# Both gates of a feature block as a 2x2 block product over two token halves with seven products

### What is the reference?

```python
left = gelu(x @ Wl + bl)                          # 2048 x 2560
u = causal_conv4(x @ Wr + br) + conv_b            # 2048 x 2560
r = sigmoid(u @ Wa + ba)                          # Wa, Wi: 2560 x 2560
i = sigmoid(u @ Wi + bi)
log_a = -8 * softplus(-lam) * r
a = exp(log_a)
beta = sqrt(maximum(1 - exp(2 * log_a), 1e-12))
h_t = a_t * h_(t-1) + beta_t * i_t * u_t          # scan over the tokens
out = (left * h) @ Wo + bo
```

### What does the change do?

Block 0 is computed as before. For blocks 1 to 19 the reduction is cut into two halves of 10 blocks of `u`, and the two gates and the two token halves form the 2x2 output. Seven products of 20 matmuls take the place of four products of 40. Four of the seven take a sum of `u` blocks on the moving side, four a sum of weights on the stationary side. Sums of `u` (40 operations of 1024 columns) are built once, sums of weights (four operations of 1280 columns) for each block. The outputs `left * h` of blocks 0 to 18 no longer stay in SBUF, since the sums of `u` lie there: they go to DRAM (`s_g`) and come back for the output product. One sum overwrites half of `u` for blocks 0 to 9; a copy of it goes to DRAM (`s_u`) first and comes back block by block.

```diff
+def gate_order():
+    out = [(1, P1), (1, P5), (1, P2)]
+    for n in range(1, KH - 1):
+        m = n + 1
+        out += [(n, P6), (m, P1), (n, P7), (m, P5), (n, P3), (n, P4)]
+        if m < KH - 1:
+            out.append((m, P2))
+    n = KH - 1
+    return out + [(n, P6), (n, P2), (n, P7), (n, P3), (n, P4)]
...
 def wino_order():
-    out = [(0, P1), (0, P2), (0, P5)]
+    out = [(0, P1), (0, P5), (0, P2)]
...
# GpSimd: weights of a block, then the stored outputs
     for b in range(2, KH):
-        po.wait_ge(S.gt_mm, 4 * (b - 1))
+        po.wait_ge(S.gt_mm, gate_done(b - 2, P4) if b > 2 else 4)
+        if b > 2:
+            po.wait_ge(S.g_sum, 4 * (b - 2))
         po.dma_start(out=M.wgt[b % 2][:], in_=M.WG[b]).then_inc(S.wg_in[b % 2], 16)
...
+    po.wait_ge(S.g_st[1], 16 * 13)
+    po.wait_ge(S.g_out, 2 * KH)
+    load_gat(1, 0, 12, S.gb_in)
+    for c in range(12, 19):
+        po.dma_start(out=M.gat[1][c], in_=M.s_g[rows(c), half(1)]).then_inc(S.gb_in, 16)
...
# TensorE
+    def gate_product(n, p):
...
+        if p == P1:
+            pe.wait_ge(S.wg_in[n % 2], 16 * (n // 2 + 1))
+            if n > 2:
+                pe.wait_ge(S.g_c21, n - 2)
...
+        elif p == P5:
+            pe.wait_ge(S.g_sum, 4 * (n - 1) + 1)
+            if n > 1:
+                pe.wait_ge(S.g_c11, n - 1)
...
+        for c in range(10):
+            for q in range(2):
...
+                mm = pe.matmul(slot[:, k:k + 512], left[:, o + c * 128:o + (c + 1) * 128], right,
+                               start=(fresh and c == 0), stop=(c == 9), skip_group_check=not fresh)
...
     pe.wait_ge(S.g_out, 40)
+    pe.wait_ge(S.gb_in, 128)
...
# ScalarE, block n
+        a.wait_ge(S.gt_mm, gate_done(n, P2))
+        a.wait_ge(S.g_out, 2 * n)
+        a.activation(out=M.gi[1][:], in_=M.pr[wino_slot(n, P2)][:], func=AF.Tanh, ...).then_inc(S.g_c11, 1)
+        a.wait_ge(S.g_c22, n)
+        a.activation(out=M.gr[0][:], in_=M.gr[0][:], func=AF.Tanh, ...).then_inc(S.g_r, 1)
+        exps(n, 0)
+        take_p5(m)
+        root(2 * n)
+        step(a.activation(out=misc(M, 12), in_=misc(M, ZERO), func=AF.Tanh))
+        a.wait_ge(S.gt_mm, gate_done(n, P3))
+        a.activation(out=M.gi[0][:], in_=M.pr[wino_slot(n, P3)][:], func=AF.Tanh, ...).then_inc(S.g_c12, 1)
+        copy_p1(m)
+        a.wait_ge(S.gt_mm, gate_done(n, P4))
+        a.activation(out=M.gr[1][:], in_=M.pr[wino_slot(n, P4)][:], func=AF.Tanh, ...).then_inc(S.g_c21, 1)
+        exps(n, 1)
+        root(2 * n + 1)
...
# VectorE, block n
+        times_beta(n - 1, 1, k)
+        v.wait_ge(S.gt_mm, gate_done(n, P6))
+        v.tensor_tensor(M.pr[wino_slot(n, P3)][:], M.pr[wino_slot(n, P6)][:], M.gr[0][:],
+                        ALU.add).then_inc(S.g_seed, 1)
+        scan(n - 1, 1)
+        sum_w(m, 0)
+        sum_w(m, 1)
+        v.wait_ge(S.gt_mm, gate_done(n, P7))
+        v.tensor_tensor(M.gr[0][:], M.pr[wino_slot(n, P7)][:], M.gr[0][:], ALU.add).then_inc(S.g_c22, 1)
+        sum_w(m, 2)
+        k = drive(n, 1)
+        one_minus(2 * n)
+        sum_w(m, 3)
+        j = drive(n, 0)
+        times_beta(n, 0, j)
+        scan(n, 0)
+        one_minus(2 * n + 1)
```

More of the change, by code:

```diff
@@ L103, with gate_done, wo_slot @@
 WINO = wino_order()
+def gate_order():
[7 more added lines that the diff above has]
+    return out + [(n, P6), (n, P2), (n, P7), (n, P3), (n, P4)]
+GATE = gate_order()
+def gate_done(n, p):
+    return 4 + GATE.index((n, p)) + 1
+def wo_slot(n):
+    return 3 - (n % 8) // 2
 def wino_done(n, p):
@@ L183, in allocate @@
     hi = [174, 176, 178, 196, 198, 200, 202, 146]
[L184 to L190, removed]
+    M.gat_all = [at("gatA", KH * 1024, BF16, 64), at("gatB", 12 * 1024, BF16, 104)]
+    M.gat = [[M.gat_all[0][:, 1024 * c:1024 * c + 1024] for c in range(KH)],
+             [M.gat_all[1][:, 1024 * c:1024 * c + 1024] if c < 12 else
+              at("gatB%d" % c, 1024, BF16, hi[c - 12])[:] for c in range(KH)]]
+    M.tu1 = at("tu1", 10240, BF16, 64)
+    M.tu2 = at("tu2", 10240, BF16, 84)
+    M.tu4 = at("tu4", 10240, BF16, 104)
+    M.gs = [at("gs%d" % (i + 1), 1280, BF16, 174 + 2.5 * i) for i in range(4)]
+    M.lg = [at("lg%d" % i, 1024, BF16, 142 + 2 * i) for i in range(3)]
+    M.u12 = [at("u12_%d" % i, 1024, BF16, 128 + 2 * i) for i in range(2)]
+    M.gr = [at("gr%d" % i, 1024, F32, kb) for i, kb in enumerate((184, 196))]
+    M.gi = [at("gi%d" % i, 1024, F32, kb) for i, kb in enumerate((188, 192))]
+    M.ga = at("ga", 1024, F32, 200)
+    M.ge = at("ge", 1024, F32, 124)
     M.wo0 = [at("wo0%d" % i, 5120, BF16, kb) for i, kb in enumerate((132, 164))]
@@ L232, in allocate @@
     S.consts = sem("consts")
-    S.sp_exp = sem("sp_exp")
-    S.sp_add = sem("sp_add")
-    S.sp_ln = sem("sp_ln")
+    S.vec_act = sem("vec_act")
+    S.vec_dve = sem("vec_dve")
     S.vec_ok = sem("vec_ok")
@@ L275, in allocate @@
     S.wg_in = sems("wg_in", 2)
-    S.lf_in = sems("lf_in", 2)
+    S.lf_in = sems("lf_in", 3)
     S.gt_mm = sem("gt_mm")
     S.gt_ev = sem("gt_ev")
+    S.g_c11 = sem("g_c11")
+    S.g_p5 = sem("g_p5")
+    S.g_c12 = sem("g_c12")
+    S.g_seed = sem("g_seed")
+    S.g_cp = sem("g_cp")
+    S.g_c22 = sem("g_c22")
+    S.g_c21 = sem("g_c21")
+    S.g_r = sem("g_r")
+    S.g_ti = sem("g_ti")
+    S.g_tu = sem("g_tu")
+    S.g_sum = sem("g_sum")
+    S.g_ga = sem("g_ga")
+    S.u_st = sem("u_st")
+    S.u12_in = sems("u12_in", 2)
+    S.g_st = sems("g_st", 3)
+    S.ga_in = sems("ga_in", 2)
+    S.gb_in = sem("gb_in")
     S.g_exp = sem("g_exp")
@@ L289, in allocate @@
     S.wo_ev = sem("wo_ev")
-    S.wr_in = sems("wr_in", 14)
+    S.wr_in = sems("wr_in", 7)
     S.tw = sem("tw")
@@ L395, in sync_program @@
         turn_xq(0, j)
+    for b in range(10):
+        sp.wait_ge(S.cv_done, b + 1)
+        sp.dma_start(out=M.s_u[rows(b), :], in_=M.u[b][:, half(0)]).then_inc(S.u_st, 16)
     for b in range(KH):
@@ L399, in sync_program, with load_left, load_u12 @@
         sp.dma_start(out=M.s_left[rows(b), :], in_=M.lst[b % 2][:]).then_inc(S.lf_st[b % 2], 16)
-    def load_left(b):
-        if b < 2:
+    def load_left(t):
+        b, kh = divmod(t, 2)
+        if t == 0:
             for i in (0, 1):
                 sp.wait_ge(S.lf_st[i], 8 * KH)
-            sp.wait_ge(S.pr_mm, proj_done(36))
             for g in (0, 1):
                 sp.wait_ge(S.wt_st[g], 256)
[L408 to L414, removed]
+        if t >= 3:
+            sp.wait_ge(S.g_st[t % 3], 16 * (t // 3))
+        sp.dma_start(out=M.lg[t % 3][:], in_=M.s_left[rows(b), half(kh)]).then_inc(S.lf_in[t % 3], 16)
+    def load_u12(b):
+        if b == 1:
+            sp.wait_ge(S.u_st, 160)
+            sp.wait_ge(S.pr_mm, proj_done(36))
+        if b >= 3:
+            sp.wait_ge(S.g_ti, 2 * (b - 2) + 1)
+        sp.dma_start(out=M.u12[b % 2][:], in_=M.s_u[rows(b), :]).then_inc(S.u12_in[b % 2], 16)
+    for t in range(3):
+        load_left(t)
+    load_u12(1)
+    for t in range(38):
+        b, kh = divmod(t, 2)
+        sp.wait_ge(S.g_out, t + 1)
+        sp.dma_start(out=M.s_g[rows(b), half(kh)], in_=M.lg[t % 3][:]).then_inc(S.g_st[t % 3], 16)
+        if kh == 0 and b + 2 < 10:
+            load_u12(b + 2)
+        if t + 3 < 40:
+            load_left(t + 3)
+    for i in range(3):
+        sp.wait_ge(S.g_st[i], 16 * len(range(i, 38, 3)))
     def load_xs(n):
@@ L517, in gpsimd_program, with load_gat @@
     for b in range(2, KH):
-        po.wait_ge(S.gt_mm, 4 * (b - 1))
+        po.wait_ge(S.gt_mm, gate_done(b - 2, P4) if b > 2 else 4)
+        if b > 2:
+            po.wait_ge(S.g_sum, 4 * (b - 2))
         po.dma_start(out=M.wgt[b % 2][:], in_=M.WG[b]).then_inc(S.wg_in[b % 2], 16)
-    for i in (0, 1):
-        po.wait_ge(S.gt_mm, 4 * (19 + i))
-        po.dma_start(out=M.wo0[i][:], in_=M.WO[0][:, i * 5120:(i + 1) * 5120]).then_inc(S.wo0_in[i], 16)
+    def load_gat(kh, lo, hi, sem):
+        src = M.s_g[lo * 128:hi * 128, half(kh)].rearrange("(c p) t -> p c t", p=128)
+        out = M.gat_all[kh][:, lo * 1024:hi * 1024].rearrange("p (c t) -> p c t", t=1024)
+        po.dma_start(out=out, in_=src).then_inc(sem, 16)
+    po.wait_ge(S.gt_mm, gate_done(18, P4))
+    po.wait_ge(S.g_sum, 4 * 18)
+    po.dma_start(out=M.wo0[0][:], in_=M.WO[0][:, 0:5120]).then_inc(S.wo0_in[0], 16)
+    for i in range(3):
+        po.wait_ge(S.g_st[i], 16 * len(range(i, 36, 3)))
+    load_gat(0, 0, 10, S.ga_in[0])
+    po.wait_ge(S.gt_mm, gate_done(19, P6))
+    po.wait_ge(S.g_st[0], 16 * 13)
+    load_gat(0, 10, 19, S.ga_in[1])
+    po.wait_ge(S.gt_mm, gate_done(19, P4))
+    po.dma_start(out=M.wo0[1][:], in_=M.WO[0][:, 5120:10240]).then_inc(S.wo0_in[1], 16)
+    po.wait_ge(S.g_st[1], 16 * 13)
[3 more added lines that the diff above has]
+        po.dma_start(out=M.gat[1][c], in_=M.s_g[rows(c), half(1)]).then_inc(S.gb_in, 16)
     def load_wr(c):
         o = (c % 2) * 4096
-        po.dma_start(out=M.wr[c][:], in_=M.s_w8[c // 2][:, o:o + 4096]).then_inc(S.wr_in[c], 16)
```

(248 more changed lines are left out.)

33 lines of the change are left out of this document (16 added, 17 removed).

### What does the profiler show before the change?

How to read it: one execution, slowest core, us unless ns; L and a number is a source line. 1 busy time by engine, 2 the same in 40 slices (tenths; PEclk the granted TensorE clock), 3 DMA queues, 4 the chain that set the end, 5 groups by cost and what they waited for, 6 DMA issues and landing times.

```text
span 2063.3 us, 23605 instructions; the slowest of 8 cores (2045.5 to 2063.3 us)
## 1 busy us (share of the span) xinstructions
PE 1964.8 (95%) x9266; PEld 898.5 (44%) x9266; DVE 929.1 (45%) x1058; ACT 729.0 (35%) x650; POOL 144.6 (7%) x253
## 2 busy tenths in 40 slices
PE   1689999999999999999999999999999999988998
PEld 0234444444444444444444444444444444433443
DVE  6756652455540130023333333333334385656554
ACT  4677764332321111144444444444442000011210
POOL 2000100000002231000000000000000000000000
PEclk9999999999999999999999999999999999998999
DMA  9567643444448897121313131313135994684763
GB/s 305 183 170 211 184 127 87 70 74 82 82 79 150 165 177 148 46 67 36 72 36 72 36 72 36 72 36 72 36 62 110 204 273 123 179 242 130 227 191 112
DMA packets 119229, 249.62 MB, mean 121 GB/s; under 512 B 67536, under 2 KB 71760, under 8 KB 104144
## 3 DMA queue, kind: packets, MB, share of 16 engines
q0 software_dynamic: 29424, 173.03, 36.5%
q1 hardware_dynamic: 89696, 75.09, 13.2%
HBM read 221.35 MB, written 85.98 MB: 149 GB/s over the span
## 4 chain that ended last, share of the span: by engine, by line
PE 90%; DMA 5%; DVE 2%; issue 1%; ACT 0%; POOL 0%; another core or an unknown queue 0%; DVEq 0%; SPq 0%; POOLq 0%; ACTq 0%
PE pp L691 33%; PE pp L673 27%; PE pp L701 12%; PE pp L610 9%; PE pp L561 8%; DMA wf<-WfT 2%; DMA xqqT<-xqq 1%; DMA s_x<-x 1%; DMA xqT<-xq 1%; PE pp L630 1%; DMA x<-xN 0%; ACT wq L842 0%; POOL wf L471 0%; DVE wf L1137 0%; DVE x L994 0%
## 5 line engine op out<-in xcount | busy, mean ns | idle before, releaser
L691 PE MATMUL pp<-u,wgt 128*128 128x512 bf16 x3200 | 690.8, 379 | 0.0
L673 PE MATMUL pp<-znT,wp 128*128 128x512 bf16 x2560 | 552.9, 379 | 0.0
L691 PEld LDWEIGHTS pp<-u,wgt 128*128 128x128 bf16 x3200 | 313.1, 98 | 377.6
L673 PEld LDWEIGHTS pp<-znT,wp 128*128 128x128 bf16 x2560 | 250.4, 98 | 301.6
L561 PE MATMUL pp<-wq,xqT 128*128 128x512 fp8e4 x1024 | 227.7, 384 | 4.6 <-ACT wq L842 2.9
L1197 DVE SCALAR_TENSOR_TENSOR ti<-ti,u 128x1024 f32<-128x1024 f32 x40 | 49.0, 1226 | 268.1 <-ACT ti L912 268.1
L1185 DVE SCALAR_TENSOR_TENSOR uacc<-rin,vecs,uacc 128x2048 f32<-128x2048 f32 x40 | 94.0, 2351 | 137.4 <-ACT uacc L882 135.3
L561 PEld LDWEIGHTS pp<-wq,xqT 128*128 128x128 bf16 x1024 | 100.4, 99 | 125.6 <-issue 11.0
L701 PE MATMUL pp<-wo,gatB 128*128 128x512 bf16 x640 | 138.8, 379 | 0.0
L701 PE MATMUL pp<-wo,gatA 128*128 128x512 bf16 x640 | 138.8, 379 | 0.0
L898 ACT ACTIVATE tr<-pp,vecs 128x1024 f32<-128x1024 f32 x40 | 44.6, 1114 | 250.9 <-PE pp L691 250.9
(11 more groups left out here) (118 smaller groups left out, 1421.6 us busy)
## 6 DMA issues: line engine op xcount, KB each, us to landing
wgt<-WG POOLq DMA_DIRECT2D x20, 1280.0 KB, 10.2
wp<-WP POOLq DMA_DIRECT2D x40, 512.0 KB, 7.7
x<-xN POOLq DMA_DIRECT2D x16, 1024.0 KB, 7.1
wf<-WfT POOLq DMA_DIRECT2D x16, 1024.0 KB, 35.7
s_x<-x POOLq DMA_DIRECT2D x16, 1024.0 KB, 5.5
s_x<-vbo POOLq DMA_DIRECT2D x16, 1024.0 KB, 12.6
xs<-s_x SPq DMA_DIRECT2D x64, 256.0 KB, 5.4
s_x<-xs SPq DMA_DIRECT2D x64, 256.0 KB, 5.3
```

The lines of the kernel that those rows point to most:

```text
L673: mm = pe.matmul(M.pr[n % 4][:, q * 512:(q + 1) * 512], M.wp[b % 4][:, i * 128:(i + 1) * 128], M.znT[:, o:o + 512], start=(i == 0), stop=( ...
L691: mm = pe.matmul(M.pr[m % 4][:, q * 512:(q + 1) * 512], M.wgt[b % 2][:, k:k + 128], M.u[c][:, o:o + 512], start=(c == 0), stop=(c == KH - 1))
```

### How long did it take before?

| what | value |
|---|---|
| median of 3 runs | 2068.87 us (2066.9 to 2071.31) |
| profiled execution, its own time | 2064.84 us |
| its span, slowest core | 2063.3 us |
| spans of the cores | 2045.5 to 2063.3 us |
| TensorE busy with matmuls | 1964.8 us (95%) |
| VectorE busy | 929.1 us (45%) |
| ScalarE busy | 729.0 us (35%) |
| gate matmuls on the chain that ended last | 33% of the span |
| granted TensorE clock, slowest core | 0.992 |

### Faster or slower?

New time over old: 0.9932, so faster.

The kernel after took 2055.2 us (median of 4 runs, 2049.72 to 2055.83) against 2067.89 us for the kernel before beside it: a ratio of 0.9932, 95% interval 0.9909 to 0.9954, or 12.7 us less. The forecast was 28 us less, with a range of 2014 to 2062 us.

The account below looks back on a forecast made before the run. TensorE was taken to bound the gate stage, with weight loads making it wait: 2069 - 82 + 43 + 8 + 3.5 = 2041 us, 8 times in 10 between 2014 and 2062 us; faster by over 0.2%: 0.88.

Parts of the forecast that it names:

- The work removed: Gate stage: 380 fewer matmuls on TensorE, 2820 for 3200, worth 82 us, all on the path if TensorE stays fed.
- The wait for weights: Gate stage, blocks 3 to 19: load takes 11.1 us with hops against 8.6 us; TensorE waits 2.5 us each, 43 us.
- The strongest way to the other side: Added output stores and loads lengthen the weight load to 15 us; 119 us of waits, about 2117 us; slower: 0.09.
- The ring of VectorE and ScalarE: Gate stage, P7 to P5 of the block after next: 30.5 to 31 us a block, below the load's 32.7, costing nothing.
- The fetch of stored outputs: Second halves of 19 outputs, 4.8 MB, fetched only after the last output: some 8 us of wait, an estimate.
- the last stage: P5 waits for its sums anyway and P2 now comes behind it: 3.5 us added.

### Why the forecast had the sign and the main wait right, and more than half of its gain was missing

The main cause of the measured outcome: seven products of 20 matmuls for four of 40 removed 82 us of TensorE's work, and the late weight load gave about 55 us of it back on the slowest core (51 us in the medians over the cores). The kernel took 2055.2 us in place of 2067.9 us. In the kernel after, TensorE waited 42.8 us in 17 waits for weights, and the product after five of them ran in part at the low clock, which cost 8.8 us; 2.9 us more are 0.16 us at each wait, in which the next product could already have started. With the half of the weights that P1 and P2 need loaded six products sooner, and the other half when it was before, the gate stage fell from 663.5 to 612.1 us and the kernel from 2055.2 to 2012.1 us. With the whole load one product later the kernel took 2181.5 us. The second cost is the output product, 17.8 us longer, because its second half waits for outputs that are fetched from DRAM too late.

Point by point, on the core that was slowest before and after:

- The work removed was forecast as 380 matmuls at 0.216 us, 82 us. Measured: 690.7 us before, 608.8 us of matmuls after. Right.
- The wait for weights was forecast as 2.5 us in each of 17 blocks, 43 us, from the end of P4, the issue 0.5 us later, 10.3 us to landing and two products of 4.3 us in between. Measured: 42.8 us in 17 waits, 1.5 to 4.1 us each. The mechanism was right: with the load in two halves the wait was gone. That the size was met to the microsecond holds for the slowest core alone: the waits came to 31.2 to 42.8 us over the cores, 36.7 us in the median.
- The granted clock was left out of the sum, without a reason given. After waits of 2.35 to 4.1 us five P1 products took 5.8 to 7.1 us where 4.5 us is normal; the granted clock was 0.50, that is 1.2 GHz, in the first 4.2 us of the longest. This and the idle ends of the pipeline made the load cost 55 us, not 43. This is a term of the sum that was missing, about 12 us.
- The strongest way to the other side was a weight load that the new stores and loads of outputs lengthen to 15 us, and 2117 us. It did not come: the load landed 10.2 us after its issue, before and after.
- The ring of VectorE and ScalarE, from one block's products round to the accumulator that P5 of a later block takes over, was forecast as 30.5 to 31 us a block, hidden under the load. Hidden it was, but the sum was too long: with the load out of the way a block took 30.21 us, TensorE's own time, and P5 never waited for the ring. The forecast did not list the dozen operations that it added up, so which of them was too long stays open. In the timeline one engine's next operation often starts 0.1 us before the listed end of the one before, and a sum of the listed lengths counts that time twice.
- The fetch of stored outputs was forecast as 8 us of wait, an estimate for which no row was named. This is the other term that was mis-sized: it measured 15.2 us on the slowest core (9.5 to 15.2 over the cores), and the output product grew by 17.8 us in all, 2.0 us of it in slower matmuls: in the first 4 us after the wait the granted clock was 0.51. The last output was ready at 1556.8, and 8 loads with 4.8 MB landed 20 to 28 us after their issue, along with 8 loads of 256 KB that went out at the same moment. With ten of the nineteen outputs fetched 16 us sooner the stage fell by 6.0 us, and by 7.0 us when the same was done on top of the weights in two halves.
- In the last stage the new order of products puts P2 behind P5. This was forecast to cost 3.5 us, P2's own time, since P5 waits for the sums of its inputs anyway and P2 no longer fills part of that wait. Measured, the last stage did not grow: 220.0 and 219.0 us on core 1, a median of 218.8 and 213.1 us over the cores. This step failed, for it left out a second wait. Before, TensorE stood still again between P5 and P6, until VectorE had added P1's accumulator into the output `z`, which it does only after the statistics of the last output tiles. P2, now behind P5, fills that wait.

The two waits on core 1, first in the kernel before, then in the kernel after (start, length, idle time before). In the second pair the row between the waits is P2:

```profile
1861.67 6.34 PE L610 MATMUL pp<-wr,S 128*128 128x512 fp8e4 x16 [11.47 <-DVE S L1056]
1870.93 8.59 PE L610 MATMUL pp<-wr,S 128*128 128x512 fp8e4 x32 [2.92 <-DVE z L1077]
...
1853.85 5.04 PE L699 MATMUL pp<-wr,S 128*128 128x512 fp8e4 x16 [16.11 <-DVE S L1247]
1858.72 3.62 PE L699 MATMUL pp<-wr,xqqT 128*128 128x512 fp8e4 x16
1863.45 7.07 PE L699 MATMUL pp<-wr,S 128*128 128x512 fp8e4 x32 [1.11 <-DVE z L1268]
```

The second wait fell from 2.9 to 1.1 us, and the products from P6 on (8.59 us before, at a mean granted clock of 0.81) ran at the full clock in 7.07 us. With the wait for the sums taken off, the last stage took 206.1 to 208.7 us over the cores before and 202.9 to 204.5 us after. What is left is that wait: 11.5 us before and 16.1 us after on core 1, 1.3 and 0.6 us on core 2. Just before it VectorE had itself waited for a transposing load (DMA `xqqT<-xqq`), at most 9.7 us before and 12.9 us after on core 1, 3.2 us after on core 2. Why this load lands later on one core than on another was not tested.

The sum was -82 + 43 + 8 + 3.5 = -28 us. With the measured terms of core 1 it is -81.9 + 42.8 + 8.8 + 2.9 + 2.1 + 17.8 - 1.0 - 1.3 = -9.8 us, beside -10.0 us in the spans and -12.7 us in the medians. (The 2.1 us are one wait for VectorE in block 1, the last two terms the last stage and the time ahead of the gates.) What is missing against the forecast is the clock and the larger cost of the output product; the 3.5 us of the last stage, forecast and not spent, hid part of it. The time lay in the upper part of the forecast range, 2014 to 2062 us.

### What carries over to other kernels?

A scheme that takes an eighth of the work off the bottleneck engine shortens the time in which everything else must happen. Redo the sum for each buffer: here the load took 10 us, the old order left it a whole block, and the new order left it 8.6 us, although only a quarter of the buffer was in use so long. Splitting the load by last use gave 43 us with no more memory, more than three times the gain of the whole change before it. When a forecast has the bottleneck engine waiting in every round, price the clock after the wait too: with waits of 1.2 to 4.4 us it added between a seventh and a half to them, depending on the core (a fifth on the slowest), with waits of 8.4 us a quarter. And before you charge a moved piece of work its full time, look for a later wait that it will fill.

### What did the runs show of the hardware?

The clock does not fall after every wait of the same length. In the kernel after, P1 after a wait of 2.35 us took 6.16 us, while P1 after the wait of 3.80 us took the normal 4.48 us. In the timeline of TensorE in the kernel after:

```profile
960.88 4.48 PE L825 MATMUL pp<-u,wgt 128*128 128x512 bf16 x20 [3.80 <-DMA wgt<-WG]
...
1028.86 7.08 PE L825 MATMUL pp<-u,wgt 128*128 128x512 bf16 x20 [4.09 <-DMA wgt<-WG]
...
1163.67 6.16 PE L825 MATMUL pp<-u,wgt 128*128 128x512 bf16 x20 [2.35 <-DMA wgt<-WG]
...
1394.36 4.48 PE L825 MATMUL pp<-u,wgt 128*128 128x512 bf16 x20 [2.40 <-DMA wgt<-WG]
```

Over the cores, 4 to 9 of the 17 products behind a wait were slow, and the surcharge was 6 to 17 us. In the run with the later load, whose waits were 8.4 us on average on this core, all 17 were slow here, and the surcharge was 35.6 us, 2.1 us each; on the other cores 16 or all 17 were seen slow, at 33 to 39 us in all. So after long waits the price of the clock was nearly the same on each core, while after waits of about 2 us not even its mean was. Landing times moved too: the same 1280 KB load took 10.2 us in the kernels before and after and 11.6 us when it was issued 4.3 us later in the block, and on the slowest core of the run with the split load the halves of 640 KB took 7.6 us (the half behind P4) and 9.9 us (the other, issued 4.4 us later) in the median. The two were partly under way at once, so no run here shows what 640 KB take alone.
